# Attention kernel: running and spread maxima in a PSUM bank, score banks lent to the value phases

## The chip, the cores and the metric
One Trainium2 chip, all 8 cores (two dies of four). Every core runs the same program on its own 256 of the 2048 query rows; nothing is exchanged. The metric is the device time of the slowest core, in microseconds (us), of one execution. Engines: TensorE (PE in the profile, PEld its weight loads), VectorE (DVE), ScalarE (ACT), GpSimd (POOL) and the sync engine (SP), which only issues DMAs.

## What is computed
One transformer layer with adaptive layer norm. x is 2048 x 512, fp32; there are 16 heads of 128.

```python
mod = (silu(c) @ wmod); sa, ca, ga, sb, cb, gb = 6 rows of mod     # ga, gb kept away from 0
h = layernorm(x) * (1 + ca) + sa
k, q, v = h @ W_K[i], h @ W_Q[i], h @ W_V[i]                       # head i
p = softmax(causal_mask(q @ k.T) / sqrt(128))
x = x + ga * sum_i (p @ v) @ W_O[i]
h = layernorm(x) * (1 + cb) + sb
y = (silu(h @ Wgate.T) * (h @ Wup.T)) @ Wdown.T                     # 4-bit weights, scales per 128
x = x + gb * y / sqrt(mean(y * y) + 1e-6)
```

## The kernel before
All products are made of fp16 pairs: a value is held as a high part and a low part (`_hi`, `_lo`), and `split_matmul` (L71) issues three matmuls for each product. ScalarE writes the high part of a result out of PSUM, and VectorE then writes the low part (result minus high part) from the same bank. Only then is the bank free for another job.

**Loop.** The heads go in 8 pairs (PAIR = 2, G = 8). Loop index i runs over 0 to 8, and each i has two phases of KT = 16 steps, one step k for each 128 keys. In the *score phase* S of i, TensorE makes the scores of pair i (`scores`), ScalarE copies them to the SBUF tile `score` (`copy_scores`), and VectorE takes the running maximum over the key tiles into `top` (`maxima`). In the *value phase* V of i, VectorE subtracts the maximum from the scores (`shift`, two steps ahead), ScalarE takes the exponential twice, once as the fp16 part `prob_hi`, once in place as fp32 (`exponentials`), VectorE writes `prob_lo`, GpSimd adds the exponentials up in `acc` (`add_exponentials`), and TensorE makes the value sums of the pair *before*, i-1 (`value_sums`). ScalarE may write `prob` of a step only after TensorE's value sums of that step (`v_done`). A causal mask makes later key tiles narrower: step k has 256 - 16 k queries for each of two heads, so from 512 down to 32 columns.

**Side jobs.** Between the steps TensorE runs jobs for the next and the last pairs, each in one bank of 512 fp32 columns: `q` (queries, 2), `kk` (own keys, 4), `qp` (queries in key space, 2, needed by scores 8 to 15), `vv` (own values, 4), `kt` (key weights turned, 2), `norm`, `sums` (softmax sums), `out` (output product, 4), `turn` and `spread` (below), `mod` (modulation, 3). The tables `S_JOBS`, `V_JOBS` and so on say after which step each is issued; tables `S_AFTER`, `V_AFTER` in the blocks of ScalarE and VectorE say after which step the same job is taken out of its bank. All queues are in order, so a place in a table is also a place in a queue: an evacuation at step k stands behind that step's exponential or maximum.

**Banks.** PSUM has eight banks: `ps_u` (4, of which three hold the value sums), `ps_s` (2, scores of even and odd steps), `ps_x` (2). The jobs take turns, from `turn` 0 on, in three banks: `ps_x[0]`, `ps_x[1]` and `ps_u[3]` (`X_BANK`). Before a job is issued, `spare_bank` waits until the job three before it has been evacuated (`evacuated`).

**From running to spread maximum.** After the last `maxima` of a pair: TensorE turns `top` (4 transposes, `turn_maxima`); VectorE reduces the turned bank to `most`, one maximum for each query (`overall_maxima`), and multiplies it by the identity into `top`; TensorE multiplies that by ones (`spread_maxima`), which gives every partition the row of maxima; ScalarE copies it to the SBUF tile `top_row` (`copy_maxima`); VectorE's `shift` subtracts it. ScalarE runs up to three squares of raw weights (`square`, for `norm`) ahead of `copy_maxima`. In the value phases 3, 4 and 6 VectorE also decodes packed 4-bit weights (`decode_codes`, after step 14).

## Time and profile before

| | us |
|---|---|
| median of 3 runs (lowest, highest) | 711.26 (709.96, 712.66) |
| profiled execution | 705.15 |
| its span on the slowest core (core 3) | 703.4 |
| spans of the 8 cores | 698.2 to 703.4 |
| PE busy | 583.8 (83%) |
| DVE busy | 487.8 (69%) |
| ACT busy | 349.2 (50%) |
| POOL busy | 319.7 (45%) |
| mean granted clock of TensorE, core 3 | 0.909 |

The rows further down come from the profiled execution. A time in them counts from the start of the span. The granted clock is a share of 2.4 GHz. Of the span, 0 to 57 us prepare the tokens, the head pairs take about 57 to 605 us (one pair takes 60 to 67 us), and the rest is the last pair's output and the second half of the layer.

### The profile page before, as it was taken

The numbers are of one execution on the slowest core, as the hardware profiler recorded it, in microseconds if no ns is written. First come the engines' busy times: TensorE is split into PE (matmuls) and PEld (weight loads), VectorE is DVE, ScalarE is ACT, GpSimd is POOL, SyncE is SP. The second block draws the span as 40 slices with busy tenths as digits, with TensorE's granted clock in tenths as the row PEclk, the third lists the DMA queues.
The fourth block names the chain that finished last, engine by engine and source line by source line (L and its number), as shares of the span: only waits on it lengthen the run. The fifth ranks groups of instructions, "written<-read, shape, count | busy, mean of one in ns | idle before, by whom it ended". The sixth has DMA issues, their size and how long they took to land.

```text
span 703.4 us, 13431 instructions; the slowest of 8 cores (698.2 to 703.4 us)
## 1 busy us (share of the span) xinstructions
PE 583.8 (83%) x5179; PEld 464.0 (66%) x5179; DVE 487.8 (69%) x889; ACT 349.2 (50%) x743; POOL 319.7 (45%) x307
## 2 busy tenths in 40 slices
PE   5767635889799979978997899799789889776896
PEld 5635434478488749847874687498467679665684
DVE  1666636794966778597868877685965691456786
ACT  2635529746553745655364537454552160433775
POOL 0322554470565339056624843391643050573572
PEclk9996978899899989989999999899899995898799
DMA  7910005020012002000200210010031400000000
GB/s 217 295 56 1 0 31 133 1 90 2 0 32 90 2 0 92 32 1 25 98 1 1 80 62 1 1 62 1 1 110 41 144 7 1 1 1 2 1 1 30
DMA packets 19871, 30.81 MB, mean 44 GB/s; under 512 B 4192, under 2 KB 6752, under 8 KB 19808
## 3 DMA queue, kind: packets, MB, share of 16 engines
q1 hardware_dynamic: 19808, 29.96, 13.7%
q8 instruction: 41, 0.67, 0.4%
q14 instruction: 22, 0.18, 0.1%
HBM read 29.43 MB, written 0.52 MB: 43 GB/s over the span
## 4 chain that ended last, share of the span: by engine, by line
PE 49%; DVE 27%; ACT 9%; issue 7%; POOL 4%; DMA 2%; SPq 1%; ACTq 0%; DVEq 0%; POOLq 0%
DVE prob_lo L1350 7%; DVE score L1344 7%; PE ps_u L73 5%; PE ps_x L73 5%; PE ps_u L74 5%; PE ps_u L75 5%; PE ps_x L74 5%; PE ps_x L75 5%; PE ps_s L73 3%; PE ps_s L75 3%; PE ps_s L74 3%; ACT square_junk L935 2%; DMA x_in<-in_x 2%; DVE top L1330 2%; PE ps_u L583 2%
## 5 line engine op out<-in xcount | busy, mean ns | idle before, releaser
L1710 POOL TENSOR_TENSOR acc<-acc,score 128x480 f32<-128x480 f32 (+14 forms) x120 | 100.5, 838 | 113.8 <-ACT score L1007 106.6
L990 ACT ACTIVATE score<-ps_s,q_back 128x512 f32<-128x512 f32 (+15 forms) x128 | 62.5, 488 | 138.9 <-PE ps_s L683 138.0
L1330 DVE TENSOR_TENSOR top<-top,score 128x480 f32<-128x480 f32 (+14 forms) x120 | 84.5, 704 | 64.6 <-ACT score L990 63.1
L1006 ACT ACTIVATE prob_hi<-score 128x512 f16<-128x512 f32 (+15 forms) x128 | 54.7, 428 | 113.2 <-PE ps_u L75 63.4
L1350 DVE TENSOR_TENSOR prob_lo<-score,prob_hi 128x512 f16<-128x512 f32 (+15 forms) x128 | 81.6, 642 | 33.5 <-ACT score L1007 32.7
L1344 DVE TENSOR_TENSOR score<-score,top_row 128x512 f32<-128x512 f32 (+15 forms) x128 | 85.7, 679 | 3.6 <-ACT top_row L997 3.6
L1707 POOL TENSOR_SCALAR acc<-score 128x512 f32<-128x512 f32 x8 | 8.5, 1064 | 140.0 <-ACT score L1007 140.0
L73 PE MATMUL ps_x<-hT_hi,wt_hi 128*128 128x512 f16 x88 | 38.2, 434 | 20.3 <-DVE kk_lo L1306 17.3
L73 PE MATMUL ps_s<-qp_hi,hT_hi 128*128 128x256 f16 (+7 forms) x256 | 50.6, 232 | 4.7 <-issue 4.7
L1007 ACT ACTIVATE score<-score 128x512 f32<-128x512 f32 (+15 forms) x128 | 53.3, 417 | 0.0
L73 PE MATMUL ps_x<-wv_hi,hT_hi 128*128 128x256 f16 x176 | 49.9, 284 | 3.1 <-DVE qp_lo L1312 2.1
L73 PE MATMUL ps_u<-prob_hi,rows 128*128 128x256 f16 (+7 forms) x256 | 50.4, 232 | 0.0
L74 PE MATMUL ps_s<-qp_lo,hT_hi 128*128 128x256 f16 (+7 forms) x256 | 50.4, 231 | 0.0
L75 PE MATMUL ps_s<-qp_hi,hT_lo 128*128 128x256 f16 (+7 forms) x256 | 50.2, 231 | 0.0
L74 PE MATMUL ps_u<-prob_lo,rows 128*128 128x256 f16 (+7 forms) x256 | 50.2, 231 | 0.0
L75 PE MATMUL ps_u<-prob_hi,rows 128*128 128x256 f16 (+7 forms) x256 | 49.8, 231 | 0.0
L74 PE MATMUL ps_x<-wv_lo,hT_hi 128*128 128x256 f16 x176 | 49.8, 283 | 0.0
L75 PE MATMUL ps_x<-wv_hi,hT_lo 128*128 128x256 f16 x176 | 49.7, 283 | 0.0
L74 PE MATMUL ps_x<-hT_lo,wt_hi 128*128 128x512 f16 x88 | 38.1, 433 | 0.0
L1672 POOL TENSOR_SCALAR w_raw<-w_raw,w_scale 128x1024 f32<-128x1024 f32 x22 | 28.7, 1302 | 20.1 <-issue 11.0
L75 PE MATMUL ps_x<-hT_hi,wt_lo 128*128 128x512 f16 x88 | 37.5, 426 | 0.0
L73 PEld LDWEIGHTS ps_s<-qp_hi,hT_hi 128*128 128x128 f16 x256 | 25.2, 101 | 12.7 <-ACT score L990 6.6
(312 smaller groups left out, 1905.4 us busy)
## 6 DMA issues: line engine op xcount, KB each, us to landing
w_raw<-in_w_all SPq DMA_DIRECT2D x32, 512.0 KB, 3.6
wm<-in_w_mod SPq DMA_DIRECT2D x4, 512.0 KB, 7.7
x_in<-in_x SPq DMA_DIRECT2D x2, 1024.0 KB, 14.8
xr<-in_x SPq DMA_DIRECT2D x2, 1024.0 KB, 17.4
wm_a<-in_w_mod SPq DMA_DIRECT2D x2, 1024.0 KB, 6.4
wm_b<-in_w_mod SPq DMA_DIRECT2D x2, 1024.0 KB, 7.9
gu_words<-in_gu_packed SPq DMA_DIRECT2D x1, 704.0 KB, 7.1
x_mine<-in_x_own SPq DMA_DIRECT2D x1, 512.0 KB, 10.3
```

The costliest lines, as they stand in the source:

```text
L73: nc.tensor.matmul(dst, stat[0], mov[0], start=start, stop=False)
L74: nc.tensor.matmul(dst, stat[0], mov[1], start=False, stop=False)
L75: return nc.tensor.matmul(dst, stat[1], mov[0], start=False, stop=stop)
L583: last = nc.tensor.matmul(bank[:, s * DC + a:s * DC + a + 1], weights[s][:, c, chunk(a)], c_silu[:, c:c + 1], start=(c == 0), stop=(c == D ...
L990: nc.scalar.activation(tile_view(score, k), s_bank(n, k), ACT.Copy, scale=q_back[:, g % 2:g % 2 + 1]).then_inc(s_copied, 1)
L1006: nc.scalar.activation(prob[0][:, at], score[:, at], ACT.Exp).then_inc(p_hi, 1)
L1007: nc.scalar.activation(score[:, at], score[:, at], ACT.Exp).then_inc(e_ready, 1)
L1330: tt(top[:, :, STEP * k:], top[:, :, STEP * k:], tile_view(score, k), ALU.max).then_inc(top_step, 1)
L1344: tt(tile_view(score, k), tile_view(score, k), top_row[:, :, STEP * k:], ALU.subtract).then_inc(shifted, 1)
L1350: tt(prob[1][:, at], score[:, at], prob[0][:, at], ALU.subtract).then_inc(p_lo, 1)
L1672: nc.gpsimd.tensor_scalar(flat, flat, w_column(g, m), 1.0, ALU.mult, ALU.mult).then_inc(w_scaled, 1)
L1710: tt(acc[:, :, STEP * k:], acc[:, :, STEP * k:], tile_view(score, k), ALU.add).then_inc(acc_step, 1)
```

## The change
- `maxima` keeps the running maximum of pairs 1 to 7 in `ps_u[3]` (`top_bank`) and no longer in SBUF. Since GpSimd and the transposes can't use it there, ScalarE copies the finished bank to `top` (`copy_maxima`, now at the start of the value phase), and `turn` waits for that copy.
- VectorE no longer multiplies by the identity. `spread_maxima` makes four products, each with one column of `most` repeated 128 times as the stationary operand and the identity as the moving one, into `ps_u[3]`. It is issued after step 1 (after step 2 in the last value phase, as before). `shift` reads that bank; `top_row` is gone.
- `ps_u[3]` is no longer a bank of the side jobs. In the value phases of i = 0 to 6 they take turns in four banks, `ps_x` and the two score banks; everywhere else in two (`bank_numbers`). A job in a score bank waits until all scores of the pair are copied; scores 0 and 1 of the next pair wait until the last job in their bank is evacuated (`last_in_bank`).
- `out` 2 and 3 go from steps 11 and 12 of the score phase to 14 and 15, `kt` from 13 and 14 to 12 and 13, each with its evacuation; the last `add_output` stands behind `overall_maxima`. The evacuations of `kk` (and of `vv` in the last value phase) stand one step earlier, some of them two. The squares are spread: Q in step 11 of the score phase, K at the start of the value phase behind `copy_maxima`, V after its step 2.

```diff
 S_JOBS = {1: [("vv", 0)], 3: [("vv", 1)], 4: [("z", 0)], 5: [("vv", 2)], 6: [("sums", 0)], 7: [("vv", 3)], 9: [("out", 0)],
-          10: [("out", 1)], 11: [("out", 2)], 12: [("out", 3)], 13: [("kt", 0)], 14: [("kt", 1)]}
+          10: [("out", 1)], 12: [("kt", 0)], 13: [("kt", 1)], 14: [("out", 2)], 15: [("out", 3)]}
...
-V_JOBS = {0: [("turn", 0), ("q", 0)], 2: [("spread", 0)], 3: [("q", 1)], 5: [("kk", 0)], 7: [("kk", 1)], 8: [("norm", 0)], 9: [("kk", 2)],
+V_JOBS = {0: [("turn", 0), ("q", 0)], 1: [("spread", 0)], 3: [("q", 1)], 5: [("kk", 0)], 7: [("kk", 1)], 8: [("norm", 0)], 9: [("kk", 2)],
...
-                seq += [j for j in pe_jobs(i, phase, k) if j[0] != "z"]
+                seq += [j for j in pe_jobs(i, phase, k) if j[0] not in ("z", "spread")]
...
-X_FROM = X_AT[("turn", 0, 0)]
-X_BANK = [n % 2 if n < X_FROM else (n - X_FROM) % 3 for n in range(len(X_SEQ))]
+def bank_numbers():
+
+    widened = {job for i in range(G - 1) for k in range(KT) for job in pe_jobs(i, "V", k)}
+    numbers, n = [], -1
+    for job in X_SEQ:
+        n = (n + 1) % (4 if job in widened else 2)
+        numbers.append(n)
+    return numbers
+
+
+X_BANK = bank_numbers()
...
+def scores_ahead(n):
+    return next(i + 1 for i in range(G) if n < SCORES_FROM[i + 1])
+
+
+def last_in_bank(i, b):
+    return max((n for n in range(SCORES_FROM[i]) if X_BANK[n] == b), default=None)
+
+
+SCORES_FROM = [X_AT[("q", 0, 0)]] + [max(X_AT[j] for k in range(KT) for j in pe_jobs(i, "V", k) if j in X_AT) + 1 for i in range(G)]
...
         n = X_BANK[X_AT[job]]
-        return ps_x[:, n, :] if n < 2 else ps_u[:, 3, :]
+        return ps_x[:, n, :] if n < 2 else ps_s[:, n - 2, :]
+
+    def top_bank():
+        return ps_u[:, 3, :].rearrange("p (h n) -> p h n", h=PAIR)
...
             if X_EARLIER[n] is not None:
                 pe.wait_ge(*evacuated(X_SEQ[X_EARLIER[n]]))
-            elif X_BANK[n] == 2:
-                pe.wait_ge(h_f32, DC * len(BLOCKS))
-                pe.wait_ge(h_hi, DC * len(BLOCKS))
+            if X_BANK[n] >= 2:
+                pe.wait_ge(s_copied, KT * scores_ahead(n))
...
             if n >= 2:
                 pe.wait_ge(s_copied, n - 1)
+            if g and k < 2 and last_in_bank(g, 2 + k) is not None:
+                pe.wait_ge(*evacuated(X_SEQ[last_in_bank(g, 2 + k)]))
             bank = s_bank(n, k)
...
         def turn_maxima(g):
             bank = spare_bank(("turn", g, 0))
-            pe.wait_ge(top_step, KT * (g + 1))
+            if g == 0:
+                pe.wait_ge(top_step, KT)
+            else:
+                pe.wait_ge(top_copied, g)
             flat = top[:, :, :].rearrange("p h n -> p (h n)")
             for b in range(PAIR * QT):
                 last = nc.tensor.transpose(bank[:, chunk(b)], flat[:, chunk(b)], ident[:, :])
             last.then_inc(top_turned, 1)
 
         def spread_maxima(g):
-            bank = spare_bank(("spread", g, 0))
-            pe.wait_ge(diag_ready, g + 1)
-            nc.tensor.matmul(bank, ones[:, :], top[:, :, :].rearrange("p h n -> p (h n)"), start=True, stop=True) \
-              .then_inc(spread_ready, 1)
+            if g == 0:
+                pe.wait_ge(h_f32, DC * len(BLOCKS))
+                pe.wait_ge(h_hi, DC * len(BLOCKS))
+            pe.wait_ge(most_ready, g + 1)
+            for b in range(PAIR * QT):
+                last = nc.tensor.matmul(ps_u[:, 3, chunk(b)], most[:, b:b + 1].to_broadcast([P, P]), ident[:, :],
+                                        start=True, stop=True)
+            last.then_inc(spread_ready, 1)
 
...
         def copy_maxima(g):
-            act.wait_ge(spread_ready, g + 1)
-            if g:
-                act.wait_ge(shifted, KT * g)
-            nc.scalar.activation(top_row[:, :, :].rearrange("p h n -> p (h n)"), x_bank(("spread", g, 0)), ACT.Copy) \
-              .then_inc(top_copied, 1)
+            act.wait_ge(top_step, KT * (g + 1))
+            if g >= 2:
+                act.wait_ge(top_turned, g)
+            nc.scalar.activation(top[:, :, :].rearrange("p h n -> p (h n)"), ps_u[:, 3, :], ACT.Copy).then_inc(top_copied, 1)
 
...
                    5: [(values_hi, -2, None)], 6: [(own_values_hi, -1, 2)], 8: [(own_values_hi, -1, 3)],
-                   14: [(keys_weight_copy, 1, 0)], 15: [(keys_weight_copy, 1, 1)]}
+                   13: [(keys_weight_copy, 1, 0)], 14: [(keys_weight_copy, 1, 1)]}
         S_AFTER_FIRST = {2: [(own_keys_hi, 0, 2)], 3: [(own_keys_hi, 0, 3)], 7: [(key_space_hi, 0, 0), (key_space_hi, 0, 1)],
                          14: [(keys_weight_copy, 1, 0)], 15: [(keys_weight_copy, 1, 1)]}
-        V_AFTER = {-1: [(query_hi, 1, 0), (copy_maxima, 0, None)], 1: [(query_hi, 1, 1)], 6: [(own_keys_hi, 1, 0)],
-                   9: [(own_keys_hi, 1, 1)], 12: [(own_keys_hi, 1, 2)], 14: [(own_keys_hi, 1, 3)],
+        V_AFTER = {-1: [(query_hi, 1, 0)], 1: [(query_hi, 1, 1)], 5: [(own_keys_hi, 1, 0)],
+                   8: [(own_keys_hi, 1, 1)], 11: [(own_keys_hi, 1, 2)], 13: [(own_keys_hi, 1, 3)],
                    15: [(key_space_hi, 1, 0), (key_space_hi, 1, 1)]}
-        V_AFTER_BEFORE_LAST = {-1: [(copy_maxima, 0, None)], 6: [(own_values_hi, 0, 0)], 9: [(own_values_hi, 0, 1)],
-                               12: [(own_values_hi, 0, 2)], 14: [(own_values_hi, 0, 3)]}
+        V_AFTER_BEFORE_LAST = {5: [(own_values_hi, 0, 0)], 8: [(own_values_hi, 0, 1)],
+                               10: [(own_values_hi, 0, 2)], 12: [(own_values_hi, 0, 3)]}
...
+                if k == 11 and 0 < i < G - 2:
+                    square("Q", i + 2)
                 other_jobs(LAST_S_AFTER if i == G else S_AFTER if i else S_AFTER_FIRST, i, "S", k)
             for k in range(-1, KT):
                 if k == -1:
-                    for m, g in (("Q", i + 2), ("K", i + 2), ("V", i + 1)):
-                        if g < G:
-                            square(m, g)
+                    if 0 < i < G:
+                        copy_maxima(i)
                     if i == 0:
+                        square("Q", 2)
                         warm_table(ACT.Exp)
+                    if i + 2 < G:
+                        square("K", i + 2)
                 elif i < G:
                     exponentials(i, k)
+                if k == 2 and i + 1 < G:
+                    square("V", i + 1)
...
+            here = top if g == 0 else top_bank()
             if k == 0:
-                if g:
-                    dve.wait_ge(spread_ready, g)
-                nc.vector.tensor_copy(top[:, :, :], tile_view(score, 0)).then_inc(top_step, 1)
+                nc.vector.tensor_copy(here[:, :, :], tile_view(score, 0)).then_inc(top_step, 1)
             else:
                 dve.wait_ge(top_step, n)
-                tt(top[:, :, STEP * k:], top[:, :, STEP * k:], tile_view(score, k), ALU.max).then_inc(top_step, 1)
+                tt(here[:, :, STEP * k:], here[:, :, STEP * k:], tile_view(score, k), ALU.max).then_inc(top_step, 1)
 
         def overall_maxima(g):
             dve.wait_ge(top_turned, g + 1)
             nc.vector.tensor_reduce(most[:, :], x_bank(("turn", g, 0)).rearrange("p (b n) -> p b n", n=P), AX_X, ALU.max) \
                 .then_inc(most_ready, 1)
-            dve.wait_ge(most_ready, g + 1)
-            n = PAIR * QT
-            tt(top[:, :, :].rearrange("p h n -> p (h n)").rearrange("p (b n) -> p b n", n=P),
-               ident[:, :].unsqueeze(1).to_broadcast([P, n, P]), most[:, :].unsqueeze(2).to_broadcast([P, n, P]),
-               ALU.mult).then_inc(diag_ready, 1)
 
         def shift(g, k):
-            dve.wait_ge(top_copied, g + 1)
-            tt(tile_view(score, k), tile_view(score, k), top_row[:, :, STEP * k:], ALU.subtract).then_inc(shifted, 1)
+            dve.wait_ge(spread_ready, g + 1)
+            tt(tile_view(score, k), tile_view(score, k), top_bank()[:, :, STEP * k:], ALU.subtract).then_inc(shifted, 1)
 
...
         S_AFTER = {1: [(sums_lo, -2, 0)], 2: [(sums_lo, -2, 1)], 3: [(own_values_lo, -1, 0)],
                    4: [(own_values_lo, -1, 1)],
                    5: [(values_lo, -2, None)], 7: [(own_values_lo, -1, 2)], 8: [(reciprocals, -1, None), (own_values_lo, -1, 3)], 10: [(add_output, -2, 0)],
-                   11: [(add_output, -2, 1)], 12: [(add_output, -2, 2)], 13: [(add_output, -2, 3)]}
+                   11: [(add_output, -2, 1)], 15: [(add_output, -2, 2)]}
         S_AFTER_FIRST = {2: [(own_keys_lo, 0, 2)], 3: [(own_keys_lo, 0, 3)], 10: [(scales, 0, None)],
                          7: [(key_space_lo, 0, 0), (key_space_lo, 0, 1)]}
-        V_AFTER = {1: [(query_lo, 1, 1)], 6: [(own_keys_lo, 1, 0)], 8: [(scales, 1, None)], 9: [(own_keys_lo, 1, 1)],
-                   12: [(own_keys_lo, 1, 2)], 14: [(own_keys_lo, 1, 3)],
+        V_AFTER = {1: [(query_lo, 1, 1)], 5: [(own_keys_lo, 1, 0)], 8: [(own_keys_lo, 1, 1)], 9: [(scales, 1, None)],
+                   11: [(own_keys_lo, 1, 2)], 13: [(own_keys_lo, 1, 3)],
                    15: [(key_space_lo, 1, 0), (key_space_lo, 1, 1)]}
-        V_AFTER_BEFORE_LAST = {6: [(own_values_lo, 0, 0)], 9: [(own_values_lo, 0, 1)], 12: [(own_values_lo, 0, 2)],
-                               14: [(own_values_lo, 0, 3)]}
+        V_AFTER_BEFORE_LAST = {5: [(own_values_lo, 0, 0)], 8: [(own_values_lo, 0, 1)], 10: [(own_values_lo, 0, 2)],
+                               12: [(own_values_lo, 0, 3)]}
...
                 overall_maxima(i)
+                if i >= 2:
+                    add_output(i - 2, 3)
+                shift(i, 0)
                 if i < G - 1:
                     query_lo(i + 1, 0)
-                shift(i, 0)
                 shift(i, 1)
             if i == G - 1:
```

## Rows read from the trace of the kernel before

**Rows 1.** The page's first part: busy time, share of the span and instructions of each engine.

```profile
PE 583.8 (83%) x5179; PEld 464.0 (66%) x5179; DVE 487.8 (69%) x889; ACT 349.2 (50%) x743; POOL 319.7 (45%) x307
```

**Rows 2.** Stages: from:to, length, busy us (instructions) by engine, TensorE clock, DMA.

```profile
170.00:203.00 33.00, 28.11 (x246) 19.28 (x244) 24.76 (x50) 18.34 (x47) 13.88 (x17) 0.90 0.00 1
...
203.00:231.00 28.00, 27.62 (x317) 24.81 (x316) 20.57 (x30) 13.75 (x27) 17.52 (x11) 1.00 0.25 76
```

**Rows 3.** TensorE's waits over the span: us in total, times, longest.

```profile
PE ps_x L73 <- DVE kk_lo L1306: 19.3, 8, 4.5
PE ps_u L73 <- DVE kk_lo L1306: 12.6, 5, 4.4
```

**Rows 4.** TensorE in value phase 1 and score phase 2: start, us, operation [idle before].

```profile
168.73 0.30 PE L704 MATMUL ps_x<-ident,top 128*128 128x128 f32 x1 [0.38 <-DVE top L1330]
...
188.49 0.61 PE L73 MATMUL ps_x<-hT_hi,wt_hi 128*128 128x512 f16 x1 [4.39 <-DVE kk_lo L1306]
...
195.30 0.38 PE L73 MATMUL ps_u<-hT_hi,wt_hi 128*128 128x512 f16 x1
...
200.75 0.23 PE L73 MATMUL ps_x<-qT_hi,wk_hi 128*128 128x128 f16 x1 [0.49 <-DVE kk_lo L1306]
...
201.73 0.27 PE L73 MATMUL ps_s<-qT_hi,kk_hi 128*128 128x256 f16 x1
...
216.15 0.27 PE L73 MATMUL ps_x<-wv_hi,hT_hi 128*128 128x256 f16 x1
```

**Rows 5.** Stages at half clock, as in group 2.

```profile
188.50:193.20 4.70, 4.70 (x12) 1.67 (x13) 4.40 (x16) 1.24 (x3) 1.13 (x2) 0.50 0.00 0
...
333.30:336.70 3.40, 3.40 (x19) 2.45 (x17) 3.30 (x3) 0.00 (x0) 3.32 (x3) 0.50 0.35 128
```

**Rows 6.** TensorE's other stalls in score phases, and ahead of the last turn.

```profile
153.88 0.27 PE L742 MATMUL ps_u<-z_scale,acc 128*128 128x1 f32 x1 [1.26 <-DVE vv_lo L1318]
...
156.28 0.40 PE L73 MATMUL ps_x<-wv_hi,hT_hi 128*128 128x256 f16 x1 [0.94 <-DVE vv_lo L1318]
...
332.31 0.28 PE L73 MATMUL ps_u<-wv_hi,hT_hi 128*128 128x256 f16 x1 [2.28 <-DVE qp_lo L1312]
...
559.65 0.30 PE L704 MATMUL ps_x<-ident,top 128*128 128x128 f32 x1 [2.05 <-DVE top L1330]
```

**Rows 7.** The page's line on all shifts; then VectorE in value phase 1.

```profile
L1344 DVE TENSOR_TENSOR score<-score,top_row 128x512 f32<-128x512 f32 (+15 forms) x128 | 85.7, 679 | 3.6 <-ACT top_row L997 3.6
...
173.72 0.69 DVE L1344 TENSOR_TENSOR score<-score,top_row 128x512 f32<-128x512 f32 x1
...
177.16 1.66 DVE L1350 TENSOR_TENSOR prob_lo<-score,prob_hi 128x480 f16<-128x480 f32 x1
...
183.69 0.55 DVE L1350 TENSOR_TENSOR prob_lo<-score,prob_hi 128x384 f16<-128x384 f32 x1
...
187.70 0.74 DVE L1306 SCALAR_TENSOR_TENSOR kk_lo<-ps_x,k_evict,kk_hi 128x512 f16<-128x512 f32 x1
...
199.36 0.29 DVE L1350 TENSOR_TENSOR prob_lo<-score,prob_hi 128x128 f16<-128x128 f32 x1 [2.36 <-ACT score L1007]
```

**Rows 8.** End of value phase 1 on ScalarE and VectorE; a copy of spread maxima.

```profile
202.23 0.67 ACT L970 ACTIVATE qp_hi<-ps_x,k_evict 128x512 f16<-128x512 f32 x1
...
202.93 0.75 DVE L1312 SCALAR_TENSOR_TENSOR qp_lo<-ps_x,k_evict,qp_hi 128x512 f16<-128x512 f32 x1 [0.38 <-ACT qp_hi L970]
...
234.71 0.59 ACT L997 ACTIVATE top_row<-ps_x 128x512 f32<-128x512 f32 x1
```

**Rows 9.** Step 7 of score phase 2, ScalarE and VectorE in order of time.

```profile
216.33 0.50 ACT L990 ACTIVATE score<-ps_s,q_back 128x288 f32<-128x288 f32 x1 [0.19 <-PE ps_s L683]
...
216.87 1.12 DVE L1330 TENSOR_TENSOR top<-top,score 128x288 f32<-128x288 f32 x1 [0.17 <-ACT score L990]
...
217.91 0.74 DVE L1318 SCALAR_TENSOR_TENSOR vv_lo<-ps_x,v_evict,vv_hi 128x512 f16<-128x512 f32 x1
```

**Rows 10.** VectorE behind the first decode, value phase 3.

```profile
329.26 2.33 DVE L1350 TENSOR_TENSOR prob_lo<-score,prob_hi 128x32 f16<-128x32 f32 x1
```

More of the change, by code:

```diff
@@ L245, in build @@
     max_at = region(2 * KB)
-    top_at = region(2 * KB)
     acc_at = region(2 * KB)
@@ L271, in build @@
     top = put("top", [P, PAIR, NQ], F32, max_at)
-    top_row = put("top_row", [P, PAIR, NQ], F32, top_at)
     acc = put("acc", [P, PAIR, NQ], F32, acc_at)
@@ L390, in build @@
     s_ready, s_copied = sem("s_ready"), sem("s_copied")
-    top_step, top_turned, most_ready, diag_ready = sem("top_step"), sem("top_turned"), sem("most_ready"), sem("diag_ready")
+    top_step, top_turned, most_ready = sem("top_step"), sem("top_turned"), sem("most_ready")
     spread_ready, top_copied = sem("spread_ready"), sem("top_copied")
@@ L446, in evacuated @@
                 "mod": lambda: (mods_copied, part + 1), "turn": lambda: (most_ready, g + 1),
-                "spread": lambda: (top_copied, g + 1), "sums": lambda: (recip_ready, g + 1),
+                "sums": lambda: (recip_ready, g + 1),
                 "out": lambda: (out_added, PAIR * QT * g + part + 1)}[name]()
```

## The prediction

> **What bounds the kernel now.** I read the page's engine list first: TensorE is busy for 83% of the span, no other engine for more than 69% [rows 1]. A mean says nothing of a stage, so I cut out value phase 1 (170 to 203 us) and score phase 2 (203 to 231 us) [rows 2]. In the score phase TensorE is busy 27.6 of 28 us at full clock: whatever makes it wait there is paid in full. In the value phase it is busy 28.1 of 33 us at a mean clock of 0.90. The list of waits says why: TensorE waits 31.9 us in all for the low parts of the own keys (`kk_lo`) [rows 3]. In order of time [rows 4]: it idles 4.4 us before the third key product (`kk` 2), whose bank is freed by the split of `kk` 0, and 0.5 us before the last `qp`. The first of these is followed by 4.7 us at 1.2 GHz instead of 2.4 [rows 5]: all matmuls in it take twice as long, 2.35 us lost. The same stall stands in each of the value phases 1 to 6.
>
> **Part 1: four banks in the value phases.** `kk` 2 then follows `q` 1 in its bank, `kk` 3 follows `kk` 0, `qp` 0 follows `kk` 1. TensorE turned the maxima at 168.73 and began `kk` 3 at 195.30, 26.6 us later [rows 4]; without stall and half rate it would come there 19.8 us after the turn, 20.1 with the spread below. VectorE had `kk` 0 split at 188.4, 19.7 us after the turn [rows 7], and will be earlier. So nothing stops TensorE. Gone per phase: 4.4 + 0.5 + 2.35 = 7.25 us.
>
> **What is paid for that at the end of the value phase.** Banks 2 and 3 are the score banks. Scores 0 and 1 of the next pair now wait until their last guest is split: `qp` 1 and `kk` 2 (pairs 1, 3, 5, 7), or `qp` 0 and `qp` 1 (pairs 2, 4, 6). Before, TensorE issued scores 0 at 201.73 [rows 4] while ScalarE still had both `qp_hi` (from 202.23) and VectorE both `qp_lo` ahead (202.93 to 204.34) [rows 8]. ScalarE can't be earlier, because its last exponential waits for TensorE's last value sum. So odd pairs wait 204.34 - 201.73 = 2.6 us. Even pairs wait 0.65 us less, since scores 0 runs between the two splits.
>
> **Part 2: maxima in the bank.** At the phase's start there is one more step on the path, the copy of the bank to SBUF: 0.59 us [rows 8] and a wake-up, 0.65 us (later in the kernel the two moved `out` products stand in this place and wait for the copies of `kt`, about as much). The spread is four products of 128 fp32 columns in place of one of 512 (no row shows such a product with 128 columns): the columns are the same, the weights are loaded four times as often; between 0 and 0.6 us, I take 0.3. The multiplication by the identity and the copy of `top_row` go, but `spread` stands behind `q` 0 and a value sum on TensorE, so the shift starts only some 0.5 us earlier.
>
> Net per value phase: -7.25 + 0.65 + 0.3 + 2.6 = -3.7 us before an odd pair, -4.35 before an even one. Value phases 1, 2 and 5 (before pairs 2, 3, 6): **-12.4 us**.
>
> **Does VectorE keep up?** Its shift and `prob_lo` are stretched wherever GpSimd adds exponentials: 448 to 480 columns take 1.66 us, 384 take 0.55 us when GpSimd is idle [rows 7]. An operation with an operand in PSUM takes 0.74 us for 512 columns in the middle of GpSimd's work [rows 9]. I take that to hold for shift and maxima too. At 0.2 us plus 1.04 ns a column a phase's 16 shifts cost 7.8 us in place of 85.7/8 = 10.7 [rows 7]: 2.9 us less; its two idle spells behind the stalled TensorE, 4.2 us with the one of 2.36 [rows 7], go as well, and it starts 0.5 us earlier. Of these 7.6 us I take 6.2, since `prob_lo` has to wait for GpSimd as before. So the last `qp_lo` would end at 204.34 - 6.2 = 198.1; TensorE's path gives 201.73 - 7.25 + 0.95 + 2.6 = 198.0. Neither waits for the other by much. The Trainium skill (SBUF — State Buffer, "Who interferes with whom") says that a VectorE instruction with two SBUF inputs shares a read port with GpSimd and one with at most one SBUF input does not; by that rule, the trace agrees. The writes of maxima into PSUM have no row: between 0 and 0.2 us each; only the eighth lies on the path.
>
> **The decode phases.** In value phases 3, 4 and 6 VectorE decodes packed weights behind `kk` 3, then its last `prob_lo` takes 2.33 us behind GpSimd, and two splits of 0.66 us bring the end of `qp_lo` to 332.9 [rows 10]. TensorE met that in the score phase (three times, this is the first): stalls of 2.28 [rows 6] and some 0.6 us and 3.4 us at half clock (1.7 us) [rows 5], 4.6 us in all. With the new wait it sits before scores 0: VectorE is 6.3 us earlier, but scores 1 still starts 0.5 to 1.1 us later than before, and after 7 us idle the clock is low (2.35 us, as after the 4.4 us stall). Net -1.75 and -1.15; before pair 7, which lost 2.5 + 1.7, it is -0.3. **-3.2 us.**
>
> **Part 3: two banks in the score phases.** `vv` 3 now follows `vv` 2 in its bank. Before, TensorE issued `vv` 3 at 216.15, right behind scores 7. `vv` 2 is split by VectorE behind the seventh step's maxima, and these wait for ScalarE's copy of scores 7: copy from 216.33, maxima from 216.87 for 1.12 us (0.5 without GpSimd), split 0.74 us [rows 9]: 218.0. TensorE stands for 1.9 us in each of seven score phases: **+13.3 us**. Nothing covers it, as TensorE is the bound there.
>
> **Ends.** In score phase 7 `mod` 0 follows `sums` and so waits for copy, maxima and reciprocal of scores 8, +1.3; `out` 2 and 3 fill part of the 2.05 us that the turn waited [rows 6], -0.4. In value phase 7 (two banks) `vv` 2 waits for the split of `vv` 0, `mod` 2 for that of `vv` 1, `vv` 3 for that of `vv` 2: +1.8. Pair 0 to 1: ScalarE's work on rows bounds that phase, so little is won: +1.0 at the boundary, +0.65 for the copy, and the stalls of 1.26 and 0.94 with their half-rate stretch [rows 6] go, -3.6. Together **+0.8 us**.
>
> Sum so far: -12.4 - 3.2 + 13.3 + 0.8 = **-1.5 us**.
>
> **The clock.** New short stalls may lower it. In this trace the stall of 2.28 us was followed by a stretch at 1.2 GHz [rows 5], and so were its two likes; after the pair of 1.26 and 0.94 us the same matmul took 0.40 instead of 0.28 us; after the one of 2.05 us the clock held [rows 6]. A 3.4 us stretch costs a busy TensorE 1.7 us. I count the 2.6 us waits before pairs 1 and 3 in full and half of the seven 1.9 us waits (they stand behind the eight thin products of `sums`, as the pair did): 5.5 x 1.7 = **+9.4 us**. The bounds are 0 and all eleven, 18.7 us.
>
> Forecast: -1.5 + 9.4 = +7.9 us. The profiled execution took 705.15 us (703.4 us of span and 1.75 around it), which gives 713.0. The median of the runs is 6.1 us above that execution; the same difference gives 711.26 + 7.9 = 719.
>
> **Rivals.** (a) *The clock holds.* All stalls as above, no new half-rate stretch: -1.5 us, 710. For it: at 2.05 us it held. Chance 0.24. (b) *Faster.* Also the decode groups lose their last wait: VectorE comes to the decode so early that the last `prob_lo` isn't behind GpSimd's 3.6 us of output weights. 2.1 us in each of three phases: -1.5 - 6.3 = -7.8, 703. It decides from the point at which that `prob_lo` takes 0.2 instead of 2.33 us. Against it: GpSimd's work comes earlier too. Chance 0.20. (c) *The PSUM operand doesn't free VectorE from GpSimd* (the change doesn't do that part). Shifts keep 10.7 us a phase, VectorE's path ends 2.9 us later in seven phases: +7.9 + 20 = 739. Against it: all rows with a PSUM operand are flat. Chance 0.06. (d) The forecast, 0.50.
> The Trainium skill (Perfetto Trace Analysis, "Optimizing Tensor Performance") wants independent matmul groups to rotate through different banks, so that one is emptied beside the next one's matmuls. In the score phases this change goes against it; by that rule, the trace agrees, as three banks leave 0.4 us of idle in 28.
>
> **Range and chances.** From (b) at 703 to the forecast with all eleven stretches and 2 us more (730): 704 to 730; outside lie (c) and parts of both ends. A measurement of this kernel tells about 0.5% (3.6 us) from no change. Faster: (b) and 0.07 of (a), 0.27. Within: 0.17 of (a) and 0.04 of (d), 0.21. Slower: 0.52.
>
> **What would show it.** TensorE's waits: `kk_lo` gone from the value phases 1 to 6; 2.0 to 2.6 us before scores 0 with `qp_lo` named; 1.9 us before `vv` 3 with `vv_lo` named; about 7 us before pairs 4 and 5. Shifts and maxima flat in GpSimd's work. Wrong if `vv` 3 starts at once, if scores 0 doesn't wait, or if VectorE's path ends well behind TensorE's.

## The result, and the profile after

The changed kernel took 717.52 us (median of 20 executions, 710.5 to 763.28) beside 711.25 us before (20, 709.17 to 713.3). The ratio of the undisturbed executions is 1.0052, 95% interval [1.003, 1.0074]: 0.5% slower. The forecast was 719 us, +1.1%. The direction held and the time lies in the range; the size forecast is twice what was measured. The ratios in this text are of executions in which neither die lagged behind the other at a lower clock; where one die lagged in nearly every execution, "second die" stands for the median span of the other die's cores.

The first part of the page, and its lines on shift, maxima and `prob_lo`; they answer to [rows 1] and [rows 7].

```profile
PE 591.2 (83%) x5227; PEld 479.0 (67%) x5227; DVE 421.1 (59%) x881; ACT 347.4 (49%) x742; POOL 305.7 (43%) x307
...
L1372 DVE TENSOR_TENSOR score<-score,ps_u 128x512 f32<-128x512 f32 (+15 forms) x128 | 53.9, 427 | 12.3 <-PE ps_u L738 12.3
L1363 DVE TENSOR_TENSOR ps_u<-ps_u,score 128x480 f32<-128x480 f32 (+14 forms) x105 | 45.3, 432 | 130.3 <-ACT score L1019 129.4
L1378 DVE TENSOR_TENSOR prob_lo<-score,prob_hi 128x512 f16<-128x512 f32 (+15 forms) x128 | 84.8, 663 | 24.3 <-ACT score L1035 23.8
```

VectorE is relieved of 67 us; the shift alone fell from 679 to 427 ns. TensorE's waits answer to [rows 3]: `kk_lo`, 31.9 us before, isn't named in the job banks any more. The scores wait instead (put down to "issue", since the profile shows no releaser; one of the eight, 4.7 us in pair 0, is there before too), and so does `vv` 3:

```profile
PE ps_s L73 <- issue: 37.5, 8, 8.2
PE ps_x L73 <- DVE vv_lo L1352: 12.2, 7, 1.7
```

This profiled execution is not a plain one. Each core in it has stretches with a granted clock of 0.81, a level that the profile of before shows on its second die alone, and little there. One on the slowest core (columns as in [rows 2]):

```profile
209.70:224.80 15.10, 13.36 (x126) 11.79 (x123) 4.75 (x10) 4.78 (x9) 5.35 (x4) 0.81 0.21 71
```

And the two dies:

```profile
die 0 (median of its cores): 713.3 us, clock 0.890
die 1 (median of its cores): 705.2 us, clock 0.897
```

The products are slower in such a stretch: those of 256 columns follow each other in 0.13 us instead of 0.11. Busy time in the stretches times 0.19 is 13 to 19 us a core here and 0 to 5 in the profile of before. The same kernel's trace in c12 (below) has no such stretch; the places are read from that one, core 0, against core 3 of before. In each window a pair runs from its scores 0 to the next pair's. Before, pairs 1 to 7 (the last window runs to the end of the kernel):

```profile
140.63:201.71 61.08, 53.62 (x532) 42.18 (x530) 45.24 (x77) 30.54 (x67) 27.30 (x25) 0.92 0.09 27
201.71:263.23 61.52, 56.26 (x571) 44.59 (x567) 45.92 (x80) 32.70 (x72) 31.40 (x27) 0.94 0.11 35
263.23:324.75 61.52, 56.19 (x570) 44.57 (x567) 46.01 (x80) 32.70 (x72) 31.16 (x27) 0.94 0.11 36
324.75:390.44 65.69, 57.52 (x571) 45.28 (x567) 52.28 (x84) 32.71 (x72) 33.58 (x27) 0.95 0.10 33
390.44:457.33 66.89, 58.88 (x572) 45.71 (x568) 52.12 (x83) 32.71 (x72) 33.43 (x27) 0.92 0.12 38
457.33:518.88 61.55, 56.60 (x570) 44.76 (x567) 45.15 (x77) 30.62 (x68) 31.39 (x27) 0.94 0.06 18
518.88:703.43 184.55, 154.23 (x1240) 129.71 (x1235) 118.21 (x226) 82.33 (x186) 80.06 (x96) 0.88 0.10 32
```

After, in c12:

```profile
137.59:195.62 58.03, 52.59 (x534) 42.99 (x535) 34.44 (x75) 30.71 (x69) 25.08 (x26) 0.94 0.10 29
195.62:256.26 60.64, 55.81 (x570) 45.68 (x571) 37.10 (x79) 32.46 (x72) 29.49 (x28) 0.97 0.13 36
256.26:323.00 66.74, 57.23 (x570) 46.37 (x570) 42.02 (x82) 32.53 (x72) 33.27 (x29) 0.91 0.11 33
323.00:391.45 68.45, 58.42 (x570) 46.93 (x570) 43.06 (x82) 32.53 (x72) 31.51 (x29) 0.90 0.11 32
391.45:453.96 62.51, 58.33 (x570) 47.00 (x570) 35.92 (x78) 32.42 (x72) 25.23 (x25) 0.93 0.14 41
453.96:521.79 67.83, 57.39 (x570) 46.50 (x570) 42.65 (x82) 30.55 (x68) 32.52 (x28) 0.91 0.15 51
521.79:705.52 183.73, 154.76 (x1238) 128.57 (x1238) 105.38 (x215) 80.82 (x182) 75.02 (x93) 0.87 0.06 20
```

Length less PE busy is TensorE's idle time. Pairs 1 and 2 are 3.1 and 0.9 us shorter. Pairs 3 to 5 are to be read together, as the wait behind a decode now falls at the end of the decoding pair and before fell into the next one: 3.6 us longer. Pair 6 and the last window: 5.5 us longer. With 3.0 us less ahead of pair 1, that is +2.1. (Idle time is the same there: a new wait of 3.17 us before scores 0 stands for one of 2.80 us for `kk_lo` in value phase 0.) TensorE's waits in order of time say with what the pairs pay:

```profile
137.62 0.37 PE L73 MATMUL ps_s<-qT_hi,kk_hi 128*128 128x256 f16 x1 [3.17 <-issue]
...
195.65 0.27 PE L73 MATMUL ps_s<-qT_hi,kk_hi 128*128 128x256 f16 x1 [1.91 <-issue]
211.98 0.28 PE L73 MATMUL ps_x<-wv_hi,hT_hi 128*128 128x256 f16 x1 [1.74 <-DVE vv_lo L1352]
...
256.29 0.27 PE L73 MATMUL ps_s<-qT_hi,kk_hi 128*128 128x256 f16 x1 [2.56 <-issue]
...
323.03 0.37 PE L73 MATMUL ps_s<-qT_hi,kk_hi 128*128 128x256 f16 x1 [7.24 <-issue]
```

Three ledgers are kept of each trace below: TensorE's **idle**; its **loss at half rate** (half of its busy time in stretches with granted clock 0.50); its **loss at 0.81**. What is left of the span is 524 to 536 us on every core of every kernel here. Before (core 3): 119.6, 52.4 and 0 us. After (c12, core 0): 123.4, 52.3 and 0.

### The profile page after: what moved, and what is told of

Same layout as the page of the kernel before. It is cut to its first block, busy times and chain, and to the rows that moved or that the text cites. A ratio compares the mean times of both kernels' runs of the same rounds, so it can differ in the third digit from the quotient of the medians.

```text
span 713.9 us, 13520 instructions; the slowest of 8 cores (705.0 to 713.9 us)
## 1 busy us (share of the span) xinstructions
PE 591.2 (83%) x5227; PEld 479.0 (67%) x5227; DVE 421.1 (59%) x881; ACT 347.4 (49%) x742; POOL 305.7 (43%) x307
## 4 chain that ended last, share of the span: by engine, by line
PE 69%; issue 9%; DVE 9%; ACT 5%; POOL 4%; DMA 2%; SPq 1%; DVEq 0%; ACTq 0%; POOLq 0%
PE ps_x L73 9%; PE ps_x L74 8%; PE ps_x L75 8%; PE ps_s L73 6%; PE ps_s L74 5%; PE ps_s L75 5%; PE ps_u L73 5%; PE ps_u L75 5%; PE ps_u L74 5%; DMA x_in<-in_x 2%; PE ps_s L821 2%; PE ps_x L603 2%; PE ps_u L614 1%; ACT score L1019 1%; DVE stats L1217 1%
## 5 line engine op out<-in xcount | busy, mean ns | idle before, releaser
L1363 DVE TENSOR_TENSOR ps_u<-ps_u,score 128x480 f32<-128x480 f32 (+14 forms) x105 | 45.3, 432 | 130.3 <-ACT score L1019 129.4
L73 PE MATMUL ps_x<-wv_hi,hT_hi 128*128 128x256 f16 x256 | 78.6, 307 | 13.7 <-DVE vv_lo L1352 12.2
L1737 POOL TENSOR_SCALAR acc<-score 128x512 f32<-128x512 f32 x8 | 4.9, 619 | 185.1 <-ACT score L1035 185.1
L74 PE MATMUL ps_x<-wv_lo,hT_hi 128*128 128x256 f16 x256 | 78.4, 306 | 0.0
L75 PE MATMUL ps_x<-wv_hi,hT_lo 128*128 128x256 f16 x256 | 78.3, 306 | 0.0
L73 PE MATMUL ps_s<-qT_hi,kk_hi 128*128 128x240 f16 (+7 forms) x128 | 35.0, 276 | 34.8 <-issue 32.7
L1372 DVE TENSOR_TENSOR score<-score,ps_u 128x512 f32<-128x512 f32 (+15 forms) x128 | 53.9, 427 | 12.3 <-PE ps_u L738 12.3
L73 PEld LDWEIGHTS ps_x<-wv_hi,hT_hi 128*128 128x128 f16 x256 | 28.1, 110 | 20.7 <-DVE vv_lo L1352 13.3
L1702 POOL TENSOR_SCALAR w_raw<-w_raw,w_scale 128x1024 f32<-128x1024 f32 x22 | 24.8, 1127 | 34.8 <-PE ps_u L75 24.9
L73 PEld LDWEIGHTS ps_s<-qT_hi,kk_hi 128*128 128x128 f16 x128 | 14.5, 113 | 37.4 <-issue 33.3
```

The lines of the kernel that those rows point to most:

```text
L73: nc.tensor.matmul(dst, stat[0], mov[0], start=start, stop=False)
L74: nc.tensor.matmul(dst, stat[0], mov[1], start=False, stop=False)
L75: return nc.tensor.matmul(dst, stat[1], mov[0], start=False, stop=stop)
L1363: tt(here[:, :, STEP * k:], here[:, :, STEP * k:], tile_view(score, k), ALU.max).then_inc(top_step, 1)
L1372: tt(tile_view(score, k), tile_view(score, k), top_bank()[:, :, STEP * k:], ALU.subtract).then_inc(shifted, 1)
L1702: nc.gpsimd.tensor_scalar(flat, flat, w_column(g, m), 1.0, ALU.mult, ALU.mult).then_inc(w_scaled, 1)
```

## The experiments

The expectations weigh four theories. A: TensorE's waits are paid in full and the clock is a side matter. B: what is saved in waits comes back as time at 0.81, on any chip. C: the stretches at 0.81 belong to the chip alone. D: they need both, such a chip and dense work of TensorE.

**c12 and c6: the kernel after, unchanged.** On one chip:

> The kernel after, unchanged, in a third place. Idle of TensorE 121 to 123 us and 42 to 48 us lost at half rate on any chip. Where no stretch at 0.81 shows, theories C and D both give 122 + 44 + 530 = 696 us of span against 702 for before, ratio 0.985 to 0.995; on a chip with such stretches on one die, 1.005 to 1.015.

No stretch at 0.81 on any core of the trace, idle 122.5 to 125.2 us, ratio 1.0014 [0.9966, 1.0062]. On another chip:

> The kernel after, unchanged, beside runs of before on a chip whose traces so far (four kernels, eight cores each) show no time at 0.81. Theory C (the stretches at 0.81 belong to the chip on which after was measured, and cost it 13 to 19 us a core there): here TensorE's idle is 121 to 123 us and its loss at half rate about 42 us as in that profile, no stretch at 0.81, and the ratio to before is 0.985 to 0.99. Theory B (the denser kernel brings them on any chip): stretches at 0.81 in every pair again and a ratio of 1.00 to 1.01.

There the first die lost 11 to 23 us at 0.81 and the second 3 to 6; the cores of the second die took 703.65 us against 700.75 before, +0.4%. So the kernel's own loss is some 3 us on either chip; theories C and D, which expected a gain where no 0.81 shows, were wrong in that, and B in expecting 0.81 everywhere.

**c11: the kernel before, unchanged**, on the chip of c12.

> The kernel before, unchanged, for a trace beside those of the other kernels of this set. Theory D (two things together: some chips put a die's clock to 0.81 for stretches, and there the more of them the denser TensorE's work is): on a chip whose before takes about 711 us, its loss at 0.81 is under 6 us a core and smaller than that of after on the same cores; on a chip where before takes about 706 us it is zero for both. Theory C (only the chip counts): the loss at 0.81 is the same for before and after on the same die.

Ratio 0.9981 [0.9956, 1.0006], so such comparisons hold to 0.3%. Cores 4 and 5 lost 20 us at 0.81 in its profile, where after, on the same chip, lost none: neither theory.

**e1: the wait before `vv` 3 taken away.**

```diff
-                   5: [(values_hi, -2, None)], 6: [(own_values_hi, -1, 2)], 8: [(own_values_hi, -1, 3)],
+                   5: [(values_hi, -2, None), (own_values_hi, -1, 2)], 8: [(own_values_hi, -1, 3)],
...
-                   5: [(values_lo, -2, None)], 7: [(own_values_lo, -1, 2)], ...
+                   5: [(values_lo, -2, None), (own_values_lo, -1, 2)], ...
```

> After with one edit: the two splits of vv 2 (ScalarE's high part, VectorE's low part) stand after step 5 of the score phase instead of after steps 6 and 7. The 1.74 us wait before vv 3 should go from all seven score phases, 12.2 us of TensorE's idle. Theory A (TensorE's waits are paid in full, the clock is a side matter): 12 us less than after, ratio to the kernel before about 0.988. Theory B (what the change took from TensorE's waits comes back as time at a granted clock of 0.81, which the profile of after shows for 9 to 15 us in each pair and that of before for at most 7 us in all on the cores of its second die): idle falls by 12 us, the time at 0.81 grows beyond after's, and less than half of the 12 us is refunded, ratio 0.997 or more.

Ratio 0.9704 [0.969, 0.9719], better than either theory. No stretch at 0.81 in its trace. Idle fell by 12.6 us (mean of the cores 111.0 against 123.6 in c12), and the loss at half rate by another 10.0 (40.0 against 50.0): behind each of the seven waits on core 0 of c12 stands a stretch at half clock, and behind 52 of the 56 on all its cores. This is the one behind the wait of 211.98:

```profile
212.40:215.90 3.50, 3.50 (x19) 2.51 (x18) 0.00 (x0) 0.00 (x0) 0.00 (x0) 0.51 0.56 154
```

On average a wait of 1.74 us costs 3.2 us here.

**e3: three banks in the value phases instead of four.**

```diff
-        n = (n + 1) % (4 if job in widened else 2)
+        n = (n + 1) % (3 if job in widened else 2)
```

> After with one number changed: the jobs of the value phases rotate over three banks (the two job banks and one score bank) instead of four. The last guest of the score bank is then kk 3 in every pair, split three steps before the phase ends, so scores 0 and 1 wait for nobody; kk 2 shares its bank with kk 0, whose split ends about 2 us before kk 2 starts. Theory A: the waits before scores 0 of the pairs 1, 2, 3 and 6 (3.2, 1.9, 2.6, 1.9 us) go, those before pairs 4, 5 and 7 shrink from 7.2 to 8.2 us to some 3 us inside the score phase, in all 20 us less than after, ratio 0.977; no wait for kk_lo returns. Theory B: idle falls by as much, half or more of it comes back as time at 0.81, ratio 0.99 or more. A third case: kk 2 waits for kk 0 again (kk_lo named before kk 2), then the fourth bank was needed and the ratio stays at 1.00 to 1.01.

0.9699 [0.9686, 0.9712]. The waits before scores 0 are gone and no `kk_lo` is back in the job banks, so the fourth bank wasn't needed; it was what made the scores wait. Idle 110.8 us, half rate 37.7. The decodes' waits are in the score phase again, as before:

```profile
PE ps_x L73 <- DVE qp_lo L1346: 17.9, 5, 6.0
PE ps_x L73 <- DVE vv_lo L1352: 12.2, 7, 1.7
```

The Trainium skill (Perfetto Trace Analysis, "Optimizing Tensor Performance") wants independent groups to rotate through different banks so that emptying one overlaps the next one's products. The traces agree: with two banks `vv` 3 waits 1.7 us, with three the `kk` wait for nothing. The fourth bank, which belongs to the scores, costs 12.8 us of idle time and gives nothing.

**e13: both edits,** twice, on two chips.

> After with both edits: the splits of vv 2 after step 5, and three banks in the value phases. Theory A: both refunds, 12 + 20 us less than after, ratio 0.96. Theory B: TensorE's idle is 30 us below after's, time at 0.81 grows further, and the ratio is 0.985 or more, close to the better of the two single edits.

> The kernel with both edits once more (0.940 on a chip without stretches at 0.81). If it meets a chip with them: theory D gives 15 us or more lost at 0.81 on the slower die and a ratio of 0.95 to 0.965; theory C gives the few us that before has there, ratio 0.94 to 0.945. On a chip without them 0.94 again.

0.9403 [0.9387, 0.942] and 0.9376 [0.9343, 0.9408]: 42 us faster than before. Theory A was nearest, though the gain is larger than its sum. Idle 98.4 us, half rate 28.3; neither trace shows a stretch at 0.81 and no core of the eleven executions a mean clock under 0.934; the pairs without a decode now run at full clock throughout:

```profile
187.07:242.12 55.05, 54.13 (x570) 44.79 (x571) 36.42 (x79) 32.35 (x72) 28.80 (x27) 1.00 0.16 40
```

**e5: the early splits alone**, in the kernel before, twice (and the same edit of `own_keys_hi` on ScalarE).

```diff
-        V_AFTER = {..., 6: [(own_keys_lo, 1, 0)], 8: [(scales, 1, None)], 9: [(own_keys_lo, 1, 1)],
-                   12: [(own_keys_lo, 1, 2)], 14: [(own_keys_lo, 1, 3)],
+        V_AFTER = {..., 5: [(own_keys_lo, 1, 0)], 8: [(own_keys_lo, 1, 1)], 9: [(scales, 1, None)],
+                   11: [(own_keys_lo, 1, 2)], 13: [(own_keys_lo, 1, 3)],
```

> Before with one edit alone: in the value phases the splits of kk 0 to kk 3 (and the scales' read of norm) stand one step earlier or later as in after; maxima, spread and the three banks of before stay. VectorE's shift and prob_lo at 1.7 us each lie ahead of the split of kk 0, so this should bring it about 2 us earlier and take 2 of the 4.4 us wait before kk 2 in six phases. Theory A: 12 us less idle and as much less time, ratio 0.983. Theory B: time at 0.81 appears where before had none, ratio 0.99 to 1.0.

> The kernel before with only the splits of the value phases one step earlier, once more (0.975 on a chip without stretches at 0.81; idle 107 us against 120, so TensorE is denser though nothing is in another bank). If it meets a chip with such stretches and dense work brings them (theory D), its loss at 0.81 on the slower die is like after's, 10 us or more. If something else of the change brings them (maxima in the bank, more transposes and copies), it has as little as before.

0.9749 [0.9708, 0.979] and 0.9649 [0.9589, 0.971], better than theory A's 0.983; idle 107.5, half rate 41.3 us in the first. (Of the three executions behind the first ratio one still had two cores at a clock of 0.89, which is why it lies higher.) The `kk_lo` wait is a third shorter ([rows 3] had 19.3 and 12.6):

```profile
PE ps_x L73 <- DVE kk_lo L1306: 13.0, 5, 3.1
PE ps_u L73 <- DVE kk_lo L1306: 7.6, 3, 3.1
```

**e8: e3 with the splits back at the steps of before** (the last diff turned round).

> The three-bank kernel with the splits of kk 0 to kk 3 put back to the steps where before has them (one later). What is left of the change in the value phases is then the maxima and the spread in the bank. If the cheaper shift of VectorE (0.6 in place of 1.7 us beside GpSimd) is what removes the kk_lo wait, kk 0 is split about 1.6 us later than in the three-bank run and still ahead of kk 2: ratio 0.970, like that run. If the earlier place of the splits did it, the wait for kk_lo is back by 1 to 2 us a phase, ratio 0.98 or more.

Second die: 697.25 us against 700.75 before, 0.995. Idle there 116.6 to 119.7 us; the `kk_lo` wait, in the score bank (first line) and in the job banks, is a third of what it was, so it takes both, the cheap shift and the early split, to end it. (Of the 16 us to e3, 7 are idle, 3 at half rate and 3 at 0.81, which needn't belong to the edit.)

```profile
PE ps_s L73 <- DVE kk_lo L1340: 6.2, 7, 2.8
...
PE ps_x L73 <- DVE kk_lo L1340: 3.0, 6, 0.5
```

**e9: e13 with the shift reading an SBUF copy of the spread maxima.**

```diff
+            nc.scalar.activation(top_row..., ps_u[:, 3, :], ACT.Copy).then_inc(row_ready, 1)
-            tt(tile_view(score, k), tile_view(score, k), top_bank()[:, :, STEP * k:], ALU.subtract)
+            tt(tile_view(score, k), tile_view(score, k), top_row[:, :, STEP * k:], ALU.subtract)
```

> The kernel with both edits (0.940), with ScalarE copying the spread bank to SBUF again and VectorE's shift reading that copy. If a shift with two SBUF operands is slowed by GpSimd's additions, the shifts go back from 54 to some 85 us in all, the split of kk 0 comes some 2 us later and kk 2 waits for it: 1 to 2 us in seven phases, ratio 0.95 to 0.96. If the operand's place doesn't matter, only the copy's 0.6 us is added where it is not hidden, ratio 0.94 to 0.946, and the shifts stay at 54 us.

Second die: 689.8 us, 0.984, more than either case had; idle 114.7 to 118.0. The same operation on the same data takes 705 ns in place of 427, and `kk` 2 waits again:

```profile
L1382 DVE TENSOR_TENSOR score<-score,top_row 128x512 f32<-128x512 f32 (+15 forms) x128 | 89.5, 705 | 17.3 <-ACT top_row L1034 17.3
```

And the list of waits:

```profile
PE ps_x L73 <- DVE kk_lo L1350: 15.6, 7, 2.4
```

Against the cores of e13 (659.7 us) that is 30 us: 18 of idle, 10 at half rate, and 4 at 0.81, which needn't belong to the edit. So with the copy that goes with it the operand's place is worth some 28 us, 4%, in this kernel. Rival (c) had 20, but for the kernel after, in which `kk` 2 doesn't stand behind `kk` 0. By the Trainium skill (SBUF — State Buffer, "Who interferes with whom") VectorE shares a port with GpSimd when both inputs are in SBUF; the trace agrees, with 705 ns against 427.

**e10: e13 with the decoding moved** to the next score phase.

```diff
+                if k == 6:
+                    decode_codes(i - 1)
+                if (i, k) == (G - 1, 9):
+                    decode(dn_words, dn_sign, dn_codes, 6, 1)
...
-                if k == KT - 2:
-                    decode_codes(i)
```

> The kernel with both edits (0.940), with VectorE's decoding of the packed weights (4 us in pairs 3 and 4, twice that in pair 6) moved from ahead of the last prob_lo of the value phase to after steps 6 and 9 of the next score phase, where VectorE idles 3.5 us. In the run with both edits pairs 4 and 5 have 6.2 and 6.4 us of TensorE's idle against 0.9 without a decode, and 1.7 and 1.5 at half rate against none. If the place of the decode is the cause, these 5.4 us and 1.6 us go in both, and as much in pair 7: 18 to 21 us, ratio 0.91 to 0.915. If the decode only moves the wait into the score phase, vv 3 or out 0 waits for VectorE there and the ratio stays above 0.93.

0.9234 [0.9168, 0.93] on a chip with held-back cores; second die 645.7 us, 0.921. Idle 81 to 86 us: pairs 4 and 5 fell from 6.3 and 6.4 us to 1.7 to 2.3 and 2.5 to 4.3 us on the second die. So most of the forecast gain came, 14 of 18 to 21 us. This is the fastest kernel of the set, 7.7% below before. `kk_lo` and `qp_lo` hold TensorE for 4.5 us in all (core 6):

```profile
PE ps_s L73 <- DVE kk_lo L1340: 1.9, 1, 1.9
PE ps_x L73 <- DVE qp_lo L1346: 1.8, 5, 0.4
PE ps_x L73 <- DVE kk_lo L1340: 0.8, 1, 0.8
```

**e18: what needs no bank.** The kernel before with the early splits and the moved decoding.

> The kernel before with two edits that touch no bank: splits of the value phases one step earlier, and VectorE's decoding moved to the next score phase. The early splits alone gave idle 107 us and 0.965 to 0.975. If the decode is worth here what it was worth with the maxima in the bank (14 us of idle), idle is 93 to 98 us and the ratio 0.95, and the bank's part of the gain is 2 to 3%. If VectorE with its shifts at 1.7 us is late in any case, the decode gives less than 6 us and the ratio is 0.96 or more.

0.9629 [0.9593, 0.9665]; second die 677.6 us, 0.967, idle 103.6 us there. It is the second case: of the decode's 14 us, 4 are left, as VectorE comes late to `vv_lo` in that score phase (3.2 us in each of two pairs). 32 us lie between this and e10 on the second die (677.6 and 645.7, on two chips whose second die takes 700.75 us with the kernel before): what the rest of the change, with its two repairs, gives. That is not the maxima's bank alone; the moved `out` products, for one, are in it (e16).

**e16: out 2 and 3 put back** behind out 1, in e13 (with their evacuations).

```diff
-          10: [("out", 1)], 12: [("kt", 0)], 13: [("kt", 1)], 14: [("out", 2)], 15: [("out", 3)]}
+          10: [("out", 1)], 11: [("out", 2)], 12: [("out", 3)], 13: [("kt", 0)], 14: [("kt", 1)]}
```

> The kernel with both edits (0.94, idle 98 us), with out 2 and 3 put back behind out 1 in the score phase, the transposes for the weight copies behind them, and their evacuations where before has them. If these two products hide the copy of the maxima, TensorE's wait for the copied maxima, 1.78 us in pair 1 alone in that run, stands in the pairs 2 to 6 as well, at 1.2 to 1.8 us, and the two waits of 0.5 us for wt_hi go: idle 5 to 8 us more, ratio 0.95. If something else hides it, idle stays at 98 to 100 us and the ratio at 0.94.

Second die: 670.7 us against 662.75 for e17 on the same chip, idle 104.0 against 98.4: the two products hide the copy, as the first case has it. TensorE's wait for the copied maxima, 1.78 us in pair 1 alone in e13, is in seven pairs:

```profile
PE ps_x L729 <- ACT top L1026: 10.3, 7, 2.7
```

**e17: the squares put back** at the start of the value phase, in e13 (their other places deleted).

```diff
+                    for m, g in (("Q", i + 2), ("K", i + 2), ("V", i + 1)):
+                        if g < G:
+                            square(m, g)
```

> The kernel with both edits, with ScalarE's three squares of 1.2 us each in one place at the start of the value phase again, behind the copy of the maxima. ScalarE idles 1.1 us there in the run with both edits, so its high part of the query comes some 1.3 us later, and the exponentials with it. If TensorE's path runs through them, 1 to 1.3 us of idle in six phases, ratio 0.945 to 0.95; if VectorE's shift or the value sums still ahead cover it, ratio 0.94 to 0.942.

Second die: 662.75 us, 0.946. The ratio is the first case's, but the idle time is the second's: 98.4 us, e13's to the tenth. What is more is 3.7 us at half rate, 1.7 of them in pair 1 on every core. So the place of the squares adds no wait of TensorE.

## Why the forecast was half right

Forecast +7.9 us: idle +12.1, half rate -4.2. (To go at half rate: 2.35 in each of six value phases, 1.7 at each of three decodes, 1.4 in pair 1. To come: 9.4, and 2.35 behind each of three decodes. The rest is idle.) Measured without 0.81, core 0 of c12 against core 3 of before: idle +3.8, half rate 0, span +2.1; +2.9 us by the medians of c6. The loss at half rate differs by up to 9 us between cores, so means are safer: over the ten cores without 0.81 in the two traces of the kernel before (c11 is the second), idle is 119.2 and half rate 52.3 us; over the eight of c12, 123.6 and 50.0. By these, idle is +4.5, half rate -2.3, span +2.1.

**Right.** `kk_lo` gone from value phases 1 to 6. Scores 0 of pairs 2, 6 and 3 wait 1.91, 1.91 and 2.56 us (forecast 1.95 and 2.6) and, behind decodes, 7.24, 7.76 and 8.17 (about 7). The profile names no releaser for them, but in c12 VectorE's two `qp_lo` run from 194.80 to 196.21, and scores 0 starts at 195.65, between the two splits as described. `vv` 3 waits 1.74 us in seven pairs (1.9), behind copy, maxima and split of step 7 in the order described (profile of after, core 2):

```profile
217.46 0.47 DVE L1363 TENSOR_TENSOR ps_u<-ps_u,score 128x288 f32<-128x288 f32 x1 [1.02 <-ACT score L1019]
217.84 0.74 DVE L1352 SCALAR_TENSOR_TENSOR vv_lo<-ps_x,v_evict,vv_hi 128x512 f16<-128x512 f32 x1
```

**Wrong: Part 2, "at the phase's start there is one more step on the path", 0.65 + 0.3 us in every phase.** It holds for pair 1 (0.38 us at the turn before, 1.78 after). From pair 2 on the turn doesn't wait: TensorE is at `out` 2 and 3 while ScalarE copies, and only 0.52 us is left ahead of the first of them (`wt_hi`), against 0.38 at the turn before. I had named these two products and set them at nothing gained. e16 shows them worth 1.1 us in most phases (5.6 in all); e17 shows that the squares are not what hides the copy. The 0.3 for the spread wasn't there either: from its first product to the next one of the value sums TensorE takes 0.90 us, before 0.87. About 4 us of the 8.

**Wrong: "Ends", +0.8.** In value phase 7 I added 1.8 us of new waits; the three new ones are 0.79, 0.70 and 0.53 us, and in return a wait of 2.47 us for `vv_last_lo` ahead of `mod` 2, which I hadn't read in the trace of before, is gone. In score phase 7 the 2.05 and 0.41 us at the last turn went whole, not 0.4 of them, for 1.11 before `mod` 0 and 1.80 for the gate. At the boundary to pair 1 I had +1.0; the new wait is 3.17 us, and the 2.80 us for `kk_lo` in value phase 0, which I hadn't counted, are gone: 0.4 in all. Together 3 us. Seven waits of 1.74 for 1.9 make the last one.

**Wrong the other way: "The clock", half of the seven waits.** On core 0 of c12 all seven bring a stretch at half clock, and so do three of the waits before scores (pairs 1, 3 and 6). Ten come, not 5.5, and they cost 16.6 us of half rate where 9.4 stood (e1 prices seven of them at 10.0 us on average). The length of a wait doesn't settle it: that before pair 6 (1.91 us) brings a stretch on all eight cores, that before pair 2, as long, on none. The decode waits lose 2.7, 2.6 and 2.3 us where 2.35 was taken for one: the low clock is granted while TensorE idles and lasts into the scores. Part of this is given back in value phase 7, where a stretch of 17.1 us at half rate shrank to 10.2 on every core (3.7 us); the forecast had nothing for it. Core 0 of c12, the wait and what follows it:

```profile
318.30:323.00 4.70, 0.00 (x0) 0.00 (x0) 4.70 (x4) 0.00 (x0) 4.62 (x3) 0.50 0.00 0
323.00:328.50 5.50, 5.47 (x28) 3.87 (x29) 2.60 (x4) 2.47 (x4) 5.25 (x5) 0.50 0.41 109
```

So the forecast was 8 us too high in idle and too low in half rate, by 4 us on the cores shown and by 2 in the mean. Between the two cores shown another 1.6 us lie in what is left of the span; in the means nothing does.

**Rivals.** (a) *The clock holds*: refuted by e1. (b) *Faster by the decode*: the last `prob_lo` of value phase 3 takes 2.32 us as before [rows 10], since GpSimd's output weights moved along (3.59 us from 325.87 here, from 327.94 before; profile of after, core 2):

```profile
324.92 2.34 DVE L1459 TENSOR_TENSOR gu_codes<-gu_codes,gu_sign 128x1408 uint32<-128x1408 uint32 x1
327.18 2.32 DVE L1378 TENSOR_TENSOR prob_lo<-score,prob_hi 128x32 f16<-128x32 f32 x1
```

(c) *The PSUM operand frees nothing*: refuted by the shift's 427 ns, and by e9's 705.

**Where the gain went.** The bank and the early splits free 31.9 us of `kk_lo` waits with their half rate. Against that stand the third bank taken from the score phases, 22 us (e1 against c12: 12.6 of idle, 10.0 of half rate), and the score banks lent out, 12.8 of idle and 12.3 of half rate (e3 against c12).

**Left open: the stretches at 0.81.** They account for the medians' standing 6.3 us apart where undisturbed cores stand 3. They are not simply a matter of dense work: e13, denser than any before it, showed none in eleven executions on two chips; on the same two chips e5, less dense, had cores with a mean clock under 0.9, as such stretches leave it, in 9 of 13; after, on the chip of c12, had cores at 720 to 724 us in 9 of 12, and before, in c11, two cores at 710 and 707 once in 11. On another chip e16 and e17, close kin of e13, had them on one die in every execution. What starts them wasn't found.

## What to carry to other kernels

A bank is priced by whom it makes wait, at its worst moment: count banks from the last guest backwards, and give the shared one to a job that is emptied well before its owner comes. A wait of 1.74 us in a dense stretch of TensorE cost nearly double here, as a stretch at half clock followed nearly every one; so such waits can be worth more than they show, and the trace has to say which. And read the last phases of the trace as closely as the steady ones: the wait for `vv_last_lo` and its long stretch at half rate stood there in plain rows.

## What was not expected of the hardware

A wait of 1.74 us was followed by a half-rate stretch in 52 cases of 56 over the cores of c12, while one of 2.05 us [rows 6] was not, and one of 1.91 us on all eight cores in one place and on none in another. A third granted clock, 0.81, came on whole dies or on pairs of neighbouring cores, for 1 to 68 us at a time; on two chips it was there in nearly every execution of the faster kernels, on the other two in some. The same subtraction took 705 ns with both operands in SBUF and 427 with one in PSUM.
